# Order of two ScalarE operations in a pipelined graph-attention kernel: a copy of transposed probabilities and an exponential trade places

### What is the reference?

```python
# layer 0: four graph-attention heads, a second graph attention, a feed-forward block
Wh = einsum('bnf,hfo->bhno', x, W)                 # H = 4, F = O = 256
e = leaky_relu(f1[..., :, None] + f2[..., None, :], 0.01)
attn = softmax(where(adj > 0, e, -1e9))
h = elu(attn @ Wh)                                 # 4 heads, concatenated to 1024 columns
out = elu(gat_heads(h, adj, W_out, a_out))
y = layernorm(relu(out @ w1 + b1) @ w2 + b2 + out) * gamma + beta
x1 = layernorm(x + y)
# layer 1: masked attention with 8 heads of 32 columns
attn = softmax(where(adj == 0, -inf, q @ k.T / sqrt(32)))
x2 = layernorm(x1 + (attn @ v) @ Wo.T + bo)
```

### What does the change do?

ACT's list holds the same operations as before, with two neighbours exchanged: `qk_probs_copy(1)`, the copy from d0 to `qk_pt`, stands ahead of the exponential from d1 to `gat_e[0]`. No operation, operand, wait or buffer is altered otherwise, and no other engine's list.

```diff
                     a.then_inc(act_done["add2_sum_f"], 1)
+                if C:
+                    qk_probs_copy(1)
                 if A:
                     act.wait_ge(pe_done["gat_done_0"], n_a)
                     act.activation(gat_e[:, 0, :], at("gat_0")[:], ACT.Exp, bias=-1.0).then_inc(act_done["gat_exp_0"], 1)
-                if C:
-                    qk_probs_copy(1)
                 if X:
                     act.wait_ge(pe_done["f_t_done"], n_x)
```

### Where does the old version spend its time?

One profiled execution on the slowest core, in us unless ns is written; L12 is line 12 of the kernel. 1 busy time (PEld: TensorE's weight loads), 2 busy tenths in 40 slices (PEclk: granted clock), 3 DMA queues, 4 the chain that ended last, 5 costly groups with the idle time before them and its releaser, 6 DMA issues.

```text
span 1124.2 us, 27642 instructions
## 1 busy us (share of the span) xinstructions
PE 1075.3 (96%) x9622; PEld 1005.5 (89%) x9622; DVE 968.8 (86%) x3378; ACT 880.6 (78%) x2734; POOL 360.0 (32%) x496
## 2 busy tenths in 40 slices
PE   8989999999999999999999999999999999999764
PEld 7879999999999999999999999999999999999753
DVE  4579899899999889999988999998899999898764
ACT  5558787887888788788878878877887887788554
POOL 1332233332233333323333332333333233332321
PEclk8999999999999999999999999999999999999988
DMA  8000000000000000000000000000000000000000
GB/s 274 29 20 10 21 30 29 2 29 29 28 28 28 28 0 28 28 28 28 28 27 1 28 28 28 28 28 23 5 28 28 28 28 28 19 1 20 10 11 29
DMA packets 27877, 32.37 MB, mean 29 GB/s; under 512 B 2694, under 2 KB 23434, under 8 KB 27578
## 3 DMA queue, kind: packets, MB, share of 16 engines
q1 hardware_dynamic: 27184, 31.47, 9.0%
q10 hardware_dynamic: 650, 0.34, 0.1%
HBM read 23.41 MB, written 8.39 MB: 28 GB/s over the span
## 4 chain that ended last, share of the span: by engine, by line
PE 91%; DVE 3%; ACT 2%; issue 1%; POOL 1%; DMA 0%; ACTq 0%; POOLq 0%; DVEq 0%
PE b L401 24%; PE d L392 16%; PE b L408 12%; PE d L610 10%; PE d L584 5%; PE b L392 4%; PE b L691 3%; PE b L670 3%; PE d L462 3%; PE b L571 2%; PE b L625 1%; PE b L430 1%; PE b L433 1%; PE b L522 1%; PE b L601 1%
## 5 line engine op out<-in xcount | busy, mean ns | idle before, releaser
L751 ACT ACTIVATE qk_p<-d,qk_max 128x128 f32<-128x128 f32 x512 | 182.6, 437 | 2.5 <-DVE qk_max L1043 2.5
L932 POOL TENSOR_TENSOR h_res<-h_res,b_r 128x256 f32<-128x256 f32 x64 | 51.2, 818 | 320.0 <-ACT h_res L769 320.0
L751 ACT ACTIVATION_READ_ACCUMULATOR qk_p<-d,qk_max 128x1 f32 x512 | 142.5, 278 | 0.0
L1043 DVE CUSTOM_DVE_ANT_0 d<-d,mask 128x128 f32<-128x128 f32 x512 | 128.8, 328 | 2.0 <-issue 2.0
L610 PE MATMUL d<-add_pt,wh 128*128 128x128 f32 x1024 | 127.8, 278 | 0.0
L401 PE MATMUL b<-wo_w_high,gat_gp_high 128*128 128x258 f32 x512 | 125.5, 283 | 1.0 <-issue 1.0
L401 PE MATMUL b<-wo_w_low,gat_gp_high 128*128 128x258 f32 x512 | 125.6, 282 | 0.0
L909 POOL TENSOR_TENSOR vare<-mv,eps 128x2 f32<-128x2 f32 x96 | 34.3, 357 | 283.9 <-DVE mv L992 283.9
L610 PEld LDWEIGHTS d<-add_pt,wh 128*128 128x128 f32 x1024 | 119.2, 192 | 6.6 <-issue 5.7
L957 POOL TENSOR_TENSOR gat_gp_low<-gat_g,gat_gp_high 128x1024 fp32r<-128x1024 f32 x32 | 76.2, 2382 | 121.3 <-ACT gat_gp_high L859 121.3
L779 ACT ACTIVATE wh<-d 128x1024 f32<-128x1024 f32 x64 | 68.3, 1067 | 54.1 <-PE d L392 54.1
(11 more groups left out here) (186 smaller groups left out, 3493.3 us busy)
## 6 DMA issues: line engine op xcount, KB each, us to landing
x_in<-in_xT SPq DMA_DIRECT2D x32, 256.0 KB, 3.2
x_res<-in_x SPq DMA_DIRECT2D x32, 256.0 KB, 3.3
out_x<-out_s SPq DMA_DIRECT2D x32, 256.0 KB, 2.2
gat_g<-in_W_headsT SPq DMA_DIRECT2D x1, 1024.0 KB, 5.2
wh<-in_W_heads SPq DMA_DIRECT2D x2, 512.0 KB, 8.6
qk_p<-in_W_outT SPq DMA_DIRECT2D x1, 1024.0 KB, 10.6
shared<-in_W_out SPq DMA_DIRECT2D x1, 1024.0 KB, 12.9
qk_pt<-in_w SPq DMA_DIRECT2D x2, 256.0 KB, 8.9
```

Of the source, the lines that this page charges most:

```text
L751: a = act.activation(qk_p[:, r, ob, b, :], at(f"qk_scores_{half}")[:, j * P:(j + 1) * P], ACT.Exp, bias=mx[:, j:j + 1], scale=-1.0, accum_ ...
L1043: d = dve.tensor_tensor_reduce(out=s, in0=s, in1=mask4[:, 0, :], scale=-1.0, scalar=3e38, op0=ALU.add, op1=ALU.min, accum_out=mx[:, j:j + 1])
```

### What were the times without the change?

| | before |
|---|---|
| median of 3 runs | 1128.88 us (1128.28 to 1131.55) |
| profiled execution | 1126.1 us, span 1124.2 us |
| granted PE clock, mean | 0.986 |
| PE busy | 1075.3 us (96%) |
| DVE busy | 968.8 us (86%) |
| ACT busy | 880.6 us (78%) |
| POOL busy | 360.0 us (32%) |
| chain that ended last | PE 91%, DVE 3%, ACT 2%, issue 1%, POOL 1% |
| PE idle before `mha_t` (L670), put down to issue | 5.3 us in 29 cases |

### Did it help?

Slower: a run takes 0.89% more time than it did.

| | before | after |
|---|---|---|
| median (lowest to highest), 5 runs each | 1128.73 us (1126.86 to 1131.55) | 1138.70 us (1136.71 to 1141.78) |
| ratio after / before, 95% interval | | 1.0089 (1.0065 to 1.0113) |
| span of the profiled execution | 1124.2 us | 1135.5 us |
| PE, ACT busy | 1075.3, 880.6 us | 1077.0, 881.5 us |
| granted PE clock, mean | 0.986 | 0.984 |

The account below looks back on a forecast made before the run. The prediction took PE, busy 96% of the span, to bound the kernel. A bubble of 0.4 less 0.15 us spare gave 0.25 to 0.3 us an iteration, times some 30, 8 us: 1137 us, range 1128 to 1142.

Parts of the forecast that it names:

- the rival, DVE's own delay: Explanation posed for the follow-up runs, no chance given: DVE begins gat_g 0.4 us later and its list is pushed back.
- The removed wait on PE: Before the product reading qk_pt: the earlier copy removes PE's wait, 0.2 to 0.3 us an iteration, without making gat2 earlier.
- The bubble on ACT: Before ACT's rounding of gat_g: a new bubble of 0.4 us, since DVE begins gat_g later.
- The spare time at `gat2`: Between the end of ACT's copy add_pt and PE's product that reads it: only 0.15 us to spare.
- No recovery later: After gat2: PE runs without a wait, ACT's and DVE's next-iteration lists hang on this product, so the shift isn't recovered.

### Why was the prediction right, and where a term was off?

The change puts ACT's copy of the second half of the transposed attention probabilities ahead of the exponential of the first graph's heads. The kernel went from 1128.73 to 1138.70 us, ratio 1.0089 (1.0065 to 1.0113); the forecast was 1137 us, with 1128 to 1142 as its range.

**The main cause** is a wait of ACT inside its in-order list. The exponential ends 0.9 us later, so DVE starts `gat_g` about 0.4 us later, and ACT, which rounds `gat_g` a little further down its list, is late by as much with all that stands behind the rounding, down to the copy `add_pt` (`add2_pt` in the program) that PE's product `gat2` reads. Counted from the transposes of `x1` on PE, `add_pt` started at 7.79 us (646.65 - 638.86) before and at 8.20 us (651.60 - 643.40) after, and `gat2` at 8.38 and 8.75 us. In the 28 iterations of the middle (from these transposes at 113.24 us to those at 1033.10 before, 111.85 to 1042.11 after) the 0.37 us add up to 10.4 us. The span of the profiled executions grew by 11.3 us, from 1124.2 to 1135.5; the rest is a filling that took 1.4 us less and an emptying that took 2.3 us more. Two runs show the cause. With the rounding moved behind `mha_t_high`, so that ACT does not wait though DVE is as late as ever, the changed kernel took 0.9997 (0.9981 to 1.0013) of the time of the kernel before. With the old order and nothing but an idle copy of 0.42 us ahead of the rounding, it took 1.0101 (1.0079 to 1.0123). So the rival, DVE's own delay, costs nothing that these times show.

**The removed wait on PE** (forecast: 0.2 to 0.3 us an iteration at `mha_t`, of no use while `add_pt` is late): right. It went (`mha_t` starts 3.46 us after the transposes of `x1` instead of 3.71), and an open wait of PE at `gat2` took its place: 0.57 us in the row after the change, while the iteration grew by 0.37. What it is worth where `add_pt` comes early was measured by two kernels that differ in the exchange alone, both with the rounding behind `add_pt`: 1133.75 against 1141.31 us, 8.02 against 8.25 us of that stretch.

**The bubble on ACT** (forecast: 0.4 us): right, `add_pt` came 0.41 us later. The profile marks only 0.25 us of it as idle, since the reading of the accumulator ahead of it counts as busy; the starts show the rest.

**The spare time at `gat2`** (forecast: 0.15 us, the gap between the end of `add_pt` at 647.09 and the start of `gat2` at 647.24): this is the term that failed. There was none. After the change, with PE waiting openly, the same gap is 0.14 us (652.01 to 652.15): it is the time of the hand-over, not slack. In the old order with the rounding moved behind `add_pt`, so that `add_pt` comes earlier, `gat2` began 8.25 us after the transposes of `x1` instead of 8.38, so before the change PE was already held up by 0.13 us, though the profile shows no idle time there. The last pair of matmuls ahead of `gat2` says the same; in the kernel before, then in that run:

```profile
646.88 0.40 PE L408 MATMUL b<-x_t_low,wk_w_high 128*128 128x256 f32 x2
647.24 1.13 PE L691 MATMUL b<-add_pt,wh 128*128 128x128 f32 x8
```

```profile
655.12 0.40 PE L408 MATMUL b<-x_t_low,wk_w_high 128*128 128x256 f32 x2
655.36 1.12 PE L691 MATMUL b<-add_pt,wh 128*128 128x128 f32 x8
```

`gat2` starts 0.36 us behind the pair in the first and 0.24 in the second. The pair's row is 0.40 us long in both, so a hold-up of up to 0.16 us is hidden under it. The open wait of 0.57 us after the change is for the same reason one of 0.73 us (8.75 against 8.02 us after the transposes, where `add_pt` comes early in the new order): the 0.13 that were there, the 0.23 that PE had won by the removed wait, and the 0.37 that the kernel lost. `add_pt` started 0.41 us later, but its row is 0.03 us shorter, so that its end moved by 0.38. So the cost was 0.37 us an iteration instead of 0.25 to 0.3, and the forecast 2 us low. The Trainium skill, page "Perfetto Trace Analysis", section "Per-engine timelines", says that the passing on of a semaphore lies outside the window that the profiler reports, and that PE's end times are estimated from the size of the instruction. The trace agrees: 0.14 us lie between the two rows of an open wait, and the row of 0.40 us is followed by the next product after 0.24.

**No recovery later** (forecast: the shift stays): right. From `gat2` to the next transposes it took 24.47 us before and 24.48 after.

The same page and section of the Trainium skill calls ACT a strict first-in, first-out engine. The trace agrees: after the change the row of the last matmuls of `q`, from 646.53 us on for 0.40 us, ended at 646.93, yet ACT, idle for 0.25 us, turned to `q_s` only at 649.26, behind the rounding that started at 648.30.

### What carries over to other kernels?

When two neighbours of an in-order list are exchanged, follow the one that became later through the other engines and back to the next wait of the same engine, and count all that stands behind that wait; the wait that was removed pays only if nothing later on the path ends last. Don't take the gap between a producer's end and its reader's start for slack: compare it with the same gap where the reader is known to wait, and compare the distance of two starts on the reader's engine with that of a run in which the input comes early. Where an operation is moved out of the way, see first what stands behind its new place. With the rounding behind `add_pt` instead of behind `mha_t_high`, PE reached `gat2` 0.36 us earlier but lost 0.47 us after it, and the kernel took 1133.75 instead of 1125.78 us.

### What did the runs show of the hardware?

A matmul group on PE can be late without any idle time in the profile: `gat2` was held up by 0.13 us in the kernel before, where the trace has 0, since the row ahead of it is 0.40 us long while the next product can start 0.24 us after that row's start. From the end of an ACT operation to the start of the PE product that waited for it openly, 0.14 us passed. An unused ACT copy of 128x384 f32 from SBUF to SBUF held the engine for 0.42 us from start to start, though its row says 0.55 us.
